# Quantised layers by halves of the columns, a sum of weights beside the power, and one GpSimd multiplication moved

## Chip, cores and metric

The kernel runs on the 8 cores of one Trainium2 chip, one batch row of 100 tokens on each. The metric is the device time of the slowest core, in microseconds. TensorE multiplies matrices (its weight loads are shown as an engine of their own, PEld), VectorE (DVE), ScalarE (ACT) and GpSimd (POOL) do the rest, and SyncE (SP) issues the DMAs.

## What is computed

A decoder of two layers runs over `x` (8, 100, 512) with a context of 722 rows: time mixing, cross attention, a mixture of eight experts, retention, a second cross attention, each with a layer norm before it and a residual around it. The last part, which the change is about, is a chain of six quantised linear layers with low-rank additions:

```python
def _dequant(q, scale):
    w = q.astype(jnp.float32) / 7.5 - 1.0
    return w * jnp.repeat(scale, GROUP, axis=1)

def _qlora_linear(x, q, scale, bias, la, lb):
    w = _dequant(q, scale)
    base = jnp.einsum('btd,od->bto', x, w) + bias
    lora = jnp.einsum('btr,or->bto', jnp.einsum('btd,rd->btr', x, la), lb)
    return base + lora

h = x                                  # x is layer-normed first
for blk in range(3):
    i0, i1 = (2 * blk, 2 * blk + 1)
    y = _qlora_linear(h, qweights[i0], scales[i0], biases[i0], lora_a[i0], lora_b[i0])
    y = _layernorm(y, ln_gamma[blk], ln_beta[blk])
    y = jax.nn.gelu(y, approximate=False)
    y = _qlora_linear(y, qweights[i1], scales[i1], biases[i1], lora_a[i1], lora_b[i1])
    h = y + h
return h                               # and is added to x
```

## The kernel before

Each engine has its own program, and counting semaphores order them. Weights stream through a ring of seven slots of 1 MB (`ring`, four chunks of 128 rows by 512 columns each). `STREAM` lists the blocks in the order in which SyncE loads them; `load_block` waits until the earlier block in that slot is used up (`AFTER`), and SyncE takes the blocks strictly in this order, so a block that waits holds all behind it. The stream ends with six pairs: the integer levels `("q", i)`, one DMA (L195), and the scales `("scale", i)`, four DMAs of 256 KB each (L200), in which eight rows are each spread over sixteen partitions. The slot of scales 3 is that of scales 2, free once the weights of layer 2 are made (`m.free[self.s[i]] = self.weighted(i)`); levels 4 and scales 4 go into slots of the attention's output weights; levels 5 into that of scales 3.

The class `Quantised` holds the six layers. GpSimd makes the weights of layers 0, 1, 2, 4 and 5 in `weight_pool`: it subtracts 7.5 from the levels (L1493) and multiplies by the scales (L1496). VectorE makes those of layer 3 (`OWN`) in `weight` (L1487), between its work for layers 0 and 1. For each layer TensorE forms the product of the low-rank factors in PSUM banks 4 to 7 (`delta`, L1535, four matmuls), and VectorE adds it to the weights chunk by chunk (`add`, L1527, four operations, semaphore `f_sum`); the layer itself is then four matmuls of 100 tokens by 512 columns (L1565), one for each chunk, into one PSUM bank, where the bias already is (L1545). A float32 matmul appears in the trace as two passes, so that four are x8. Even layers: VectorE's `norm` takes statistics of the bank (L214, L216, L218), GpSimd raises the variance to the power -0.5 (`inverse_deviation`, L226), VectorE normalises (L220); TensorE transposes the result in four pieces (L238), ScalarE applies GELU in four (L1583), and the odd layer's matmuls follow. Odd layers: VectorE adds the bank to `u` (L1606), TensorE transposes, ScalarE copies (L1579), and the next even layer follows. `keep_warm` issues unit products (L232) while TensorE waits.

GpSimd's queue in this part is written out by hand:

```python
for i in range(ffn.OWN):
    ffn.weight_pool(pool, own, i)
inverse_deviation(m, pool, 8)
inverse_deviation(m, pool, 9)
ffn.weight_pool(pool, own, 4)
inverse_deviation(m, pool, 10)
ffn.weight_pool(pool, own, 5)
inverse_deviation(m, pool, 11)
```

Power 8 belongs to the norm ahead of layer 0, and 9, 10 and 11 to the norms behind layers 0, 2 and 4.

Of the kernel before, what the change touches and what calls it, by code (L numbers as in the profile page):

```python
# [19 lines left out]
P = 128  # L20
B, S, C = 8, 100, 512
KC = C // P
# [100 lines left out]
class Core:  # L123


    def __init__(self, nc, ctx, d):
# [7 lines left out]
        self.xn = sb("xn", [S, C])  # L134
        self.stat = sb("stat", [S, 6])
        self.mv = sb("mv", [S, 2])
# [74 lines left out]
def norm(m, dve, own, src, dst, eps=EPS):  # L211

    m.norms += 1
    own(dve.bn_stats(m.stat[:, :], src))  # L214
    own.settle()
    own(dve.bn_aggr(m.mv[:, :], m.stat[:, :]))  # L216
    own.settle()
    dve.tensor_scalar(m.mv[:, 1:2], m.mv[:, 1:2], eps, None, ALU.add).then_inc(m.sem("norm_var"), 1)  # L218
    dve.wait_ge(m.sem("norm_rstd"), m.norms)
    return dve.tensor_scalar(dst, src, m.mv[:, 0:1], m.rstd[:, 0:1], ALU.subtract, ALU.mult)  # L220

# [635 lines left out]
class Attention:  # L857
# [52 lines left out]
    def ready(self):  # L910

        return self.sem("clip" if self.clip else "exp")
# [510 lines left out]
class Quantised:  # L1423

    HALF = 7.5
    Y_BANK, T_BANK, D_BANK = 0, 3, 4

# [88 lines left out]

    def add(self, dve, i):  # L1520

        m = self.m
        dve.wait_ge(*self.weighted(i))
        dve.wait_ge(m.sem("f_delta"), i + 1)
        for k in range(KC):
            w = m.slot(self.q[i])[:, k]
            dve.scalar_tensor_tensor(w, m.ps[:, self.D_BANK + k, :], self.HALF, w, ALU.mult, ALU.add).then_inc(m.sem("f_sum"), 1)  # L1527

    def delta(self, pe, i):
        m = self.m  # L1530
        if i > 0:
            pe.wait_ge(m.sem("f_sum"), KC * i)
# [5 lines left out]
    def bank(self, i):  # L1538
        return self.m.ps[0:S, self.Y_BANK + i % 3, :]

    def tensor(self, pe):
        m = self.m

        def biases(i):
            pe.matmul(self.bank(i), self.own_layer[:, i, :], self.bias, start=True, stop=False)  # L1545
# [5 lines left out]
        keep_warm(m, pe, self.Y_BANK + 1, 7)  # L1551
        for i in range(LAYERS):
            even = i % 2 == 0
            if even:
                pe.wait_ge(m.sem("f_h"), i // 2 + 1)
                to_channels(m, pe, m.xn if i == 0 else m.u, self.T_BANK).then_inc(m.sem("f_turn"), 1)
                pe.wait_ge(m.sem("f_xt"), i // 2 + 1)
            else:
                pe.wait_ge(m.sem("f_norm"), i // 2 + 1)
                to_channels(m, pe, m.xn, self.T_BANK).then_inc(m.sem("f_turn"), 1)  # L1560
# [12 lines left out]

    def scalar(self, act):
        m = self.m
        for i in range(LAYERS):
            act.wait_ge(m.sem("f_turn"), i + 1)
            if i % 2 == 0:
                act.activation(m.xt[:, :, :], turned(m, self.T_BANK), ACT.Copy).then_inc(m.sem("f_xt"), 1)  # L1579
            else:  # L1580
                for k in range(KC):
                    g = (i // 2) * KC + k
                    act.activation(m.xt[:, k, :], m.ps[:, self.T_BANK, k * S:(k + 1) * S], ACT.Gelu, scale=m.col("gamma", g),  # L1583
                                   bias=m.col("beta", g)).then_inc(m.sem("f_gelu"), 1)

    def vector(self, dve, own):

        m = self.m
        norm(m, dve, own, m.x[:, :], m.xn[:, :]).then_inc(m.sem("f_h"), 1)
        self.add(dve, 0)  # L1590
        dve.wait_ge(m.sem("f_h"), 1)
        own(dve.tensor_copy(m.u[:, :], m.xn[:, :]))
        own.settle()
        for i in range(LAYERS):
            bank = self.bank(i)
            dve.wait_ge(m.sem("f_mm"), i + 1)
            if i % 2 == 0:
                norm(m, dve, own, bank, m.xn[:, :], EPS * self.HALF ** 2).then_inc(m.sem("f_norm"), 1)
                self.add(dve, i + 1)
                if i == 0:  # L1600
                    self.weight(dve, self.OWN)
                if i == LAYERS - 2:
                    own(dve.tensor_tensor(m.x[:, :], m.x[:, :], m.u[:, :], ALU.add))
                    own.settle()
            elif i < LAYERS - 1:
                dve.scalar_tensor_tensor(m.u[:, :], bank, 1 / self.HALF, m.u[:, :], ALU.mult, ALU.add).then_inc(m.sem("f_h"), 1)  # L1606
                self.add(dve, i + 1)
                dve.wait_ge(m.sem("f_h"), i // 2 + 2)
            else:
                dve.scalar_tensor_tensor(m.x[:, :], bank, 1 / self.HALF, m.x[:, :], ALU.mult, ALU.add).then_inc(m.sem("f_out"), 1)  # L1610


def build(nc, d):
    with ExitStack() as ctx:
# [40 lines left out]
        with nc.Block() as block:  # L1655

            @block.sync
            def _(sp):
# [12 lines left out]
                for b in range(RING, len(STREAM)):  # L1671
# [9 lines left out]
                    if b == AT["scale", 1]:  # L1681
                        ffn.sync_bias(sp)
                sp.wait_ge(m.sem("f_out"), 1)
                sp.dma_start(d["out"], m.x[:, :]).then_inc(m.sem("store"), 16)
                sp.wait_ge(m.sem("store"), 16)

# [69 lines left out]
            def _(pool):  # L1756
# [34 lines left out]
                ffn.weight_pool(pool, own, 4)  # L1791
                inverse_deviation(m, pool, 10)
                ffn.weight_pool(pool, own, 5)
                inverse_deviation(m, pool, 11)
# [98 lines left out]
```

## Time and profile before

| | us |
|---|---|
| median of 3 runs (lowest, highest) | 485.49 (482.76, 486.56) |
| profiled execution, its own time | 486.01 |
| its span, slowest core (core 4) | 484.2 |
| spans of the eight cores | 479.6 to 484.2 |
| TensorE busy | 462.3 (95%) |
| VectorE busy | 327.5 (68%) |
| ScalarE busy | 281.5 (58%) |
| GpSimd busy | 172.7 (36%) |

The span reaches from the first to the last instruction of a core; the execution's own time is 1.8 us more. A busy share is an average over all stages. The quantised layers are the last 46 us of the span, and there the order of waits counts, not the shares.

### The profile page before, as it was taken

The numbers are of one execution on the slowest core, as the hardware profiler recorded it, in microseconds if no ns is written. First come the engines' busy times: TensorE is split into PE (matmuls) and PEld (weight loads), VectorE is DVE, ScalarE is ACT, GpSimd is POOL, SyncE is SP. The second block draws the span as 40 slices with busy tenths as digits, with TensorE's granted clock in tenths as the row PEclk, the third lists the DMA queues.
The fourth block names the chain that finished last, engine by engine and source line by source line (L and its number), as shares of the span: only waits on it lengthen the run. The fifth ranks groups of instructions, "written<-read, shape, count | busy, mean of one in ns | idle before, by whom it ended". The sixth has DMA issues, their size and how long they took to land.

```text
span 484.2 us, 6928 instructions; the slowest of 8 cores (479.6 to 484.2 us)
## 1 busy us (share of the span) xinstructions
PE 462.3 (95%) x2693; PEld 326.4 (67%) x2693; DVE 327.5 (68%) x424; ACT 281.5 (58%) x368; POOL 172.7 (36%) x71
## 2 busy tenths in 40 slices
PE   5999999899999999999999999987999999999996
PEld 5874566367777777777777777767898886664332
DVE  4595872798289898999999999772022125635754
ACT  1353674677299888888888889823143316631111
POOL 1000002900005575756574657400002323830880
PEclk9999999999999999999999999998999999999999
DMA  7995694060399999999999999999164207635310
GB/s 206 311 341 203 210 312 173 26 235 3 105 309 344 324 332 334 351 330 351 339 332 334 333 343 346 337 335 213 47 248 187 88 0 204 232 101 163 101 73 17
DMA packets 19532, 111.08 MB, mean 229 GB/s; under 512 B 2312, under 2 KB 3336, under 8 KB 7724
## 3 DMA queue, kind: packets, MB, share of 16 engines
q1 hardware_dynamic: 19500, 110.63, 69.1%
q8 instruction: 22, 0.36, 0.4%
q14 instruction: 10, 0.08, 0.1%
HBM read 110.42 MB, written 0.20 MB: 228 GB/s over the span
## 4 chain that ended last, share of the span: by engine, by line
PE 78%; DMA 8%; DVE 5%; ACT 4%; POOL 3%; issue 2%; POOLq 0%; DVEq 0%; ACTq 0%
PE ps L491 31%; PE ps L825 8%; PE ps L251 6%; PE ps L822 6%; PE ps L937 4%; PE ps L964 4%; DMA ring<-in_kv 4%; DMA ring<-in_w 3%; PE ps L951 3%; PE ps L1565 3%; PE ps L238 3%; PE ps L260 3%; PE ps L1186 2%; PE ps L232 1%; ACT pairs L468 1%
## 5 line engine op out<-in xcount | busy, mean ns | idle before, releaser
L476 DVE TENSOR_TENSOR pairs<-ring,pairs 128x2048 fp32r<-128x2048 f32 x67 | 160.4, 2402 | 20.8 <-ACT pairs L468 19.8
L468 ACT ACTIVATE pairs<-ring 128x2048 fp32r<-128x2048 f32 x70 | 133.6, 1913 | 9.5 <-PE ps L491 6.5
L631 POOL TENSOR_TENSOR hp<-hg,hp 128x400 fp32r<-128x400 f32 x29 | 82.4, 2842 | 80.1 <-ACT hp L565 80.1
L491 PE MATMUL ps<-pairs,hp 128*100 128x512 f32 x432 | 107.7, 398 | 1.6 <-DVE hp L573 1.5
L491 PE MATMUL ps<-pairs,xp 128*100 128x512 f32 x396 | 97.2, 394 | 0.0
L491 PEld LDWEIGHTS ps<-pairs,hp 128*100 128x100 f32 x432 | 68.2, 165 | 27.5 <-DVE hp L573 3.4
L491 PEld LDWEIGHTS ps<-pairs,xp 128*100 128x100 f32 x396 | 64.9, 164 | 26.4 <-issue 0.5
L226 POOL TENSOR_TENSOR rstd<-mv,power 100x1 f32<-100x1 f32 x11 | 6.1, 555 | 187.8 <-DVE mv L218 187.8
L1080 DVE TENSOR_SCALAR_CACHE_REDUCE pr<-ps 100x724 f32<-100x724 f32 (+1 forms) x32 | 27.9, 908 | 13.2 <-PE ps L937 13.2
L1493 POOL TENSOR_SCALAR ring<-ring 128x2048 f32<-128x2048 int32 x5 | 26.9, 5371 | 19.1 <-DMA ring<-in_qw 18.9
L540 ACT ACTIVATE hs<-ps 100x512 f32<-100x512 f32 x36 | 21.5, 597 | 13.2 <-PE ps L491 12.6
L1496 POOL TENSOR_TENSOR ring<-ring 128x2048 f32<-128x2048 f32 x5 | 22.8, 4563 | 9.7 <-DMA ring<-in_scales 9.2
L937 PE MATMUL ps<-kt,qh 64*100 64x361 f32 (+2 forms) x128 | 23.4, 483 | 2.4 <-DVE pr L1080 2.4
L848 ACT ACTIVATE vv<-ps 128x512 f32<-128x512 f32 (+1 forms) x18 | 10.7, 592 | 25.8 <-PE ps L825 25.8
L1565 PE MATMUL ps<-ring,xt 128*100 128x512 f32 x48 | 22.1, 602 | 3.4 <-ACT xt L1583 1.6
L1036 ACT ACTIVATE pr<-pr,nmax 100x722 f32<-100x722 f32 x16 | 14.3, 894 | 17.5 <-DVE pr L1080 17.5
L251 PE MATMUL ps<-xt,ring 128*128 128x100 f32 x160 | 20.1, 290 | 2.8 <-ACT xt L1399 2.8
L251 PEld LDWEIGHTS ps<-xt,ring 128*128 128x128 f32 x160 | 19.8, 206 | 3.9 <-ACT xt L1399 3.1
L1023 ACT ACTIVATE pt<-ps 128x500 f32<-128x500 f32 (+1 forms) x40 | 17.6, 482 | 7.9 <-PE ps L951 7.8
L964 PEld LDWEIGHTS ps<-pt,vv 128*32 128x32 f32 (+1 forms) x384 | 16.7, 123 | 7.9 <-ACT pt L1023 7.2
L232 PE MATMUL ps<-ident 128*128 128x128 f32 x112 | 17.6, 320 | 4.3 <-DMA ident<-in_ident 4.3
L964 PE MATMUL ps<-pt,vv 128*32 128x100 f32 (+1 forms) x384 | 19.7, 251 | 1.5 <-ACT pt L1023 1.4
(202 smaller groups left out, 675.4 us busy)
## 6 DMA issues: line engine op xcount, KB each, us to landing
ring<-in_w SPq DMA_DIRECT2D x85, 1024.0 KB, 12.4
ring<-in_qw SPq DMA_DIRECT2D x6, 1024.0 KB, 7.2
ring<-in_scales SPq DMA_DIRECT2D x24, 256.0 KB
ring<-in_kv SPq DMA_DIRECT2D x6, 768.0 KB, 15.7
lb<-in_lora_b SPq DMA_DIRECT2D x4, 384.0 KB, 15.8
ctx_t<-in_ctx SPq DMA_DIRECT2D x1, 543.0 KB, 12.5
ctx_t<-in_ctx SPq DMA_DIRECT2D x1, 540.0 KB, 17.1
bo_row<-in_bo SPq DMA_DIRECT2D x2, 200.0 KB
```

Of the source, the lines that this page charges most:

```text
L251: last = pe.matmul(m.ps[:, bank, c * S:(c + 1) * S], m.slot(b)[:, k, c * P:(c + 1) * P], src[:, k, :], start=k == 0, stop=k == KC - 1)
L468: ins = act.activation(self.pair(i)[:, 0, part], m.slot(self.raw[i])[:, part], ACT.Copy)
L476: eng.tensor_tensor(self.pair(i)[:, 1], m.slot(self.raw[i]), self.pair(i)[:, 0].bitcast(F32), ALU.subtract).then_inc(self.split(i)[0], 1)
L491: last = pe.matmul(self.m.ps[0:S, bank, :], src[:, a, k, :], w[:, b, k, :], start=start and k == 0 and a == b, stop=stop and k == KC - 1 a ...
L631: pool.tensor_tensor(self.hp[:, t % 2, 1], self.hg[:, t % 2], self.hp[:, t % 2, 0].bitcast(F32), ALU.subtract).then_inc(self.sem("h_low"), 1)
L822: last = pe.matmul(m.ps[:, bank, 0:part.stop - part.start], w[pw][:, k, c * P:(c + 1) * P], ctx[pc][:, k, part], start=first, stop=final)
L825: last = pe.matmul(m.ps[0:self.rows(j), bank, :], ctx[pc][:, k, j * P:j * P + self.rows(j)], w[pw][:, k, :], start=first, stop=final)
L937: last = pe.matmul(self.scores(j)[:, n, 0:part.stop - part.start], self.qh[rows, p, :], self.kv.kt[rows, c, part], start=True, stop=True)
L964: last = pe.matmul(m.ps[r:r + D, self.value_bank(p), c * S:(c + 1) * S], self.kv.vv[:, k, self.head(p, j), :], self.pt[:, j * KVC + k, :], ...
L1080: dve.tensor_scalar(to, self.scores(j), least, None, op, ALU.min, accum_out=self.nmax(p, j)).then_inc(self.sem("scores"), 1)
L1493: own(pool.tensor_scalar(q, q.bitcast(I32), 7.5, None, ALU.subtract))
L1565: last = pe.matmul(self.bank(i), m.xt[:, k, :], m.slot(self.q[i])[:, k, :], start=False, stop=k == KC - 1)
```

## The change

1. Every result of a layer is made in two halves of 256 columns, each in its own PSUM bank, by its own matmuls and with its own semaphore value. Statistics, normalisation, the addition to `u` and the last addition go by halves; transposes follow in pairs, and ScalarE's copy is split in two. The store of the output is two DMAs.
2. Behind even layers, and ahead of layer 0, VectorE does the first sum of the next layer's weights (chunk 0) between handing the variance to GpSimd and waiting for the power. For layers 2 and 4 the sum of chunk 0 is itself split in two.
3. Bias products are issued at other places, and `keep_warm` runs with 5 and 3 unit products instead of 7 and 4.
4. In GpSimd's queue the multiplication by the scales of layer 2 moves behind power 8. `places()` and `STREAM` stay as they are.

```diff
+def norm_halves(m, dve, own, halves, ready, eps, meanwhile):
+
+    m.norms += 1
+    for h, half in enumerate(halves):
+        dve.wait_ge(*ready(h))
+        own(dve.bn_stats(m.stat[:, h], half))
+    own.settle()
+    own(dve.bn_aggr(m.mv[:, :], m.stat[:, :, :].rearrange("s h n -> s (h n)")))
+    own.settle()
+    dve.tensor_scalar(m.mv[:, 1:2], m.mv[:, 1:2], eps, None, ALU.add).then_inc(m.sem("norm_var"), 1)
+    meanwhile()
+    dve.wait_ge(m.sem("norm_rstd"), m.norms)
+
+
+def normed(m, dve, dst, src):
     return dve.tensor_scalar(dst, src, m.mv[:, 0:1], m.rstd[:, 0:1], ALU.subtract, ALU.mult)
...
-    def weight_pool(self, pool, own, i):
+    def centred_pool(self, pool, own, i):
         m = self.m
         m.wait_block(pool, self.q[i])
         q = m.slot(self.q[i])
         own(pool.tensor_scalar(q, q.bitcast(I32), 7.5, None, ALU.subtract))
+
+    def scaled_pool(self, pool, own, i):
+        m = self.m
+        q = m.slot(self.q[i])
         m.wait_block(pool, self.s[i])
...
+        for k in range(lo, hi):
+            for cols in self.COLS if k == 0 and self.split(i) else (slice(0, C),):
+                w = m.slot(self.q[i])[:, k, cols]
+                dve.scalar_tensor_tensor(w, m.ps[:, self.D_BANK + k, cols], self.HALF, w, ALU.mult, ALU.add).then_inc(m.sem("f_sum"), 1)
...
+            src = m.u if even and i > 0 else m.xn
+            for h in range(2):
+                pe.wait_ge(m.sem("f_h" if even else "f_norm"), 2 * (i // 2) + h + 1)
+                for k in range(h * KC // 2, (h + 1) * KC // 2):
+                    last = pe.transpose(self.turned(i, k), src[:, k * P:(k + 1) * P], m.ident[0:S, 0:S])
+                last.then_inc(m.sem("f_turn"), 1)
+            if even and i > 0:
+                biases(i)
             for k in range(KC):
                 if not even:
                     pe.wait_ge(m.sem("f_gelu"), KC * (i // 2) + k + 1)
-                pe.wait_ge(m.sem("f_sum"), KC * i + k + 1)
-                last = pe.matmul(self.bank(i), m.xt[:, k, :], m.slot(self.q[i])[:, k, :], start=False, stop=k == KC - 1)
-            last.then_inc(m.sem("f_mm"), 1)
+                elif k % 2 == 0:
+                    pe.wait_ge(m.sem("f_xt"), 2 * (i // 2) + k // 2 + 1)
+                for h, cols in enumerate(self.COLS):
+                    pe.wait_ge(m.sem("f_sum"), self.summed(i, k, h))
+                    last = pe.matmul(self.result(i, h), m.xt[:, k, :], m.slot(self.q[i])[:, k, cols], start=False, stop=k == KC - 1)
+                    if k == KC - 1:
+                        last.then_inc(m.sem("f_mm"), 1)
             if i + 1 < LAYERS:
                 self.delta(pe, i + 1)
             if even:
-                for b in range(i + 1, min(i + 3, LAYERS)):
-                    biases(b)
-                keep_warm(m, pe, self.T_BANK, 4)
+                keep_warm(m, pe, self.bank(i + 1, 0), 3)
+                biases(i + 1)
...
             if i % 2 == 0:
-                norm(m, dve, own, bank, m.xn[:, :], EPS * self.HALF ** 2).then_inc(m.sem("f_norm"), 1)
-                self.add(dve, i + 1)
+                norm_halves(m, dve, own, halves, ready(i), EPS * self.HALF ** 2, lambda: self.add(dve, i + 1, 0, 1))
+                applied(halves, "f_norm")
+                self.add(dve, i + 1, 1, KC)
...
                 for i in range(ffn.OWN):
-                    ffn.weight_pool(pool, own, i)
+                    ffn.centred_pool(pool, own, i)
+                    if i < ffn.OWN - 1:
+                        ffn.scaled_pool(pool, own, i)
                 inverse_deviation(m, pool, 8)
+                ffn.scaled_pool(pool, own, ffn.OWN - 1)
                 inverse_deviation(m, pool, 9)
```

## Rows read from the trace of the kernel before

**Rows 1.** First line of the page: the slowest core, and all cores' spans.
```profile
span 484.2 us, 6928 instructions; the slowest of 8 cores (479.6 to 484.2 us)
```

**Rows 2.** Timeline, core 4, layers 1 to 3: start us, us, engine, line, count, idle.
```profile
451.22 2.72 DVE L1487 SCALAR_TENSOR_TENSOR ring<-ring 128x2048 f32<-128x2048 int32 x1
...
453.67 1.14 PE L1535 MATMUL ps<-lb,la_t 32*128 32x512 f32 x8
...
453.86 0.68 DVE L1606 SCALAR_TENSOR_TENSOR u<-ps,u 100x512 f32<-100x512 f32 x1
...
454.74 0.56 PE L238 MATMUL ps<-ident,u 100*128 100x100 f32 x4
454.95 2.48 DVE L1527 SCALAR_TENSOR_TENSOR ring<-ps,ring 128x512 f32<-128x512 f32 x4 [0.41 <-PE ps L1535]
455.34 0.51 ACT L1579 ACTIVATE xt<-ps 128x400 f32<-128x400 f32 x1 [4.35 <-PE ps L238]
...
455.90 3.68 PE L1565 MATMUL ps<-ring,xt 128*100 128x512 f32 x8 [0.59 <-ACT xt L1579]
...
459.68 0.70 DVE L214 BATCH_NORM_STATS2 stat<-ps 100x6 f32<-100x512 f32 x1 [2.25 <-PE ps L1565]
...
460.86 0.57 POOL L226 TENSOR_TENSOR rstd<-mv,power 100x1 f32<-100x1 f32 x1 [2.54 <-DVE mv L218]
...
461.46 0.81 DVE L220 TENSOR_SCALAR xn<-ps,mv,rstd 100x512 f32<-100x512 f32 x1 [0.68 <-POOL rstd L226]
...
462.33 0.56 PE L238 MATMUL ps<-ident,xn 100*128 100x100 f32 x4
462.93 1.41 ACT L1583 ACTIVATE xt<-ps,par 128x100 f32<-128x100 f32 x4 [7.08 <-PE ps L238]
...
463.42 3.68 PE L1565 MATMUL ps<-ring,xt 128*100 128x512 f32 x8 [0.53 <-ACT xt L1583]
```

**Rows 3.** Timeline of GpSimd, core 4: product of layer 2, powers, first step of layer 4.
```profile
423.78 4.55 POOL L1496 TENSOR_TENSOR ring<-ring 128x2048 f32<-128x2048 f32 x1
440.19 0.57 POOL L226 TENSOR_TENSOR rstd<-mv,power 100x1 f32<-100x1 f32 x1 [11.85 <-DVE mv L218]
...
448.15 5.38 POOL L1493 TENSOR_SCALAR ring<-ring 128x2048 f32<-128x2048 int32 x1
...
474.22 0.56 POOL L226 TENSOR_TENSOR rstd<-mv,power 100x1 f32<-100x1 f32 x1 [2.66 <-DVE mv L218]
```

**Rows 4.** Timeline of SyncE's queue: scales 3, levels 4, scales 4.
```profile
428.36 2.52 SPq L200 DMA_DIRECT2D ring<-in_scales  x4
433.31 0.33 SPq L195 DMA_DIRECT2D ring<-in_qw  x1
438.28 2.52 SPq L200 DMA_DIRECT2D ring<-in_scales  x4
```

**Rows 5.** Windows: five engines' busy us (count), then clock, DMA share, GB/s.
```profile
428.00:430.00 2.00, 2.00 (x29) 1.73 (x26) 1.11 (x3) 1.00 (x3) 0.34 (x1) 1.00 0.09 11
434.00:438.40 4.40, 4.40 (x39) 2.18 (x41) 1.06 (x3) 0.77 (x2) 0.00 (x0) 1.00 0.94 317
441.00:447.40 6.40, 5.81 (x26) 2.39 (x25) 4.06 (x9) 1.79 (x2) 0.00 (x0) 1.00 0.50 161
459.00:464.20 5.20, 4.67 (x26) 2.32 (x25) 3.77 (x8) 1.27 (x4) 3.25 (x2) 1.00 0.53 202
```

**Rows 6.** Groups by form (mean ns of one), then one timeline row of TensorE.
```profile
L1517 DVE COPY la_t<-ps 128x256 f32<-128x256 f32 x1 | 0.4, 414 | 0.0
...
L1023 ACT ACTIVATE pt<-ps 128x200 f32<-128x200 f32 x16 | 5.3, 334 | 0.0
...
20.88 3.84 PE L822 MATMUL ps<-ctx_t,ring 128*128 128x362 f32 x12
```

**Rows 7.** TensorE after its one long idle: timeline row, then a window (clock).
```profile
333.06 5.11 PE L251 MATMUL ps<-xt,ring 128*128 128x100 f32 x29 [2.78 <-ACT xt L1399]
...
333.50:336.80 3.30, 3.30 (x18) 0.50 1.08 221
```

More of the change, by code:

```diff
@@ L1524, in add, with split, summed @@
         dve.wait_ge(m.sem("f_delta"), i + 1)
-        for k in range(KC):
-            w = m.slot(self.q[i])[:, k]
-            dve.scalar_tensor_tensor(w, m.ps[:, self.D_BANK + k, :], self.HALF, w, ALU.mult, ALU.add).then_inc(m.sem("f_sum"), 1)
+        for k in range(lo, hi):
+            for cols in self.COLS if k == 0 and self.split(i) else (slice(0, C),):
+                w = m.slot(self.q[i])[:, k, cols]
+                dve.scalar_tensor_tensor(w, m.ps[:, self.D_BANK + k, cols], self.HALF, w, ALU.mult, ALU.add).then_inc(m.sem("f_sum"), 1)
+    def split(self, i):
+        return i % 2 == 0 and i > 0
+    def summed(self, i, k, h):
+        return sum(KC + self.split(n) for n in range(i)) + k + 1 + (self.split(i) and (k > 0 or h == 1))
     def delta(self, pe, i):
@@ L1544, in biases @@
         def biases(i):
-            pe.matmul(self.bank(i), self.own_layer[:, i, :], self.bias, start=True, stop=False)
+            for h, cols in enumerate(self.COLS):
+                pe.matmul(self.result(i, h), self.own_layer[:, i, :], self.bias[:, cols], start=True, stop=False)
         self.delta(pe, 0)
@@ L1576, in scalar, with ready, applied @@
         for i in range(LAYERS):
[L1577 to L1581, printed above, removed]
+            for h in range(2):
+                act.wait_ge(m.sem("f_turn"), 2 * i + h + 1)
+                part = slice(h * KC // 2, (h + 1) * KC // 2)
+                if i % 2 == 0:
+                    of = m.ps[:, self.bank(i + 1, h), 0:KC // 2 * S].rearrange("p (k s) -> p k s", s=S)
+                    act.activation(m.xt[:, part, :], of, ACT.Copy).then_inc(m.sem("f_xt"), 1)
+                    continue
+                for k in range(part.start, part.stop):
                     g = (i // 2) * KC + k
-                    act.activation(m.xt[:, k, :], m.ps[:, self.T_BANK, k * S:(k + 1) * S], ACT.Gelu, scale=m.col("gamma", g),
-                                   bias=m.col("beta", g)).then_inc(m.sem("f_gelu"), 1)
+                    act.activation(m.xt[:, k, :], self.turned(i, k), ACT.Gelu, scale=m.col("gamma", g), bias=m.col("beta", g)
+                                   ).then_inc(m.sem("f_gelu"), 1)
     def vector(self, dve, own):
         m = self.m
-        norm(m, dve, own, m.x[:, :], m.xn[:, :]).then_inc(m.sem("f_h"), 1)
-        self.add(dve, 0)
-        dve.wait_ge(m.sem("f_h"), 1)
+        def ready(i):
+            return lambda h: (m.sem("f_mm"), 2 * i + h + 1)
+        def applied(halves, done):
+            for cols, half in zip(self.COLS, halves):
+                normed(m, dve, m.xn[:, cols], half).then_inc(m.sem(done), 1)
+        own.settle()
+        halves = [m.x[:, cols] for cols in self.COLS]
+        norm_halves(m, dve, own, halves, lambda h: (m.sem("f_factor"), 2), EPS, lambda: self.add(dve, 0, 0, 1))
+        applied(halves, "f_h")
+        self.add(dve, 0, 1, KC)
+        dve.wait_ge(m.sem("f_h"), 2)
         own(dve.tensor_copy(m.u[:, :], m.xn[:, :]))
@@ L1604, in vector @@
                     own.settle()
-            elif i < LAYERS - 1:
-                dve.scalar_tensor_tensor(m.u[:, :], bank, 1 / self.HALF, m.u[:, :], ALU.mult, ALU.add).then_inc(m.sem("f_h"), 1)
+                continue
+            to, done = (m.u, "f_h") if i < LAYERS - 1 else (m.x, "f_out")
+            for h, cols in enumerate(self.COLS):
+                dve.wait_ge(*ready(i)(h))
+                dve.scalar_tensor_tensor(to[:, cols], halves[h], 1 / self.HALF, to[:, cols], ALU.mult, ALU.add).then_inc(m.sem(done), 1)
+            if i < LAYERS - 1:
                 self.add(dve, i + 1)
-                dve.wait_ge(m.sem("f_h"), i // 2 + 2)
-            else:
-                dve.scalar_tensor_tensor(m.x[:, :], bank, 1 / self.HALF, m.x[:, :], ALU.mult, ALU.add).then_inc(m.sem("f_out"), 1)
+                dve.wait_ge(m.sem("f_h"), i + 3)
 def build(nc, d):
@@ L1682, in _ @@
                         ffn.sync_bias(sp)
[L1683 to L1685 removed]
+                for h, cols in enumerate(ffn.COLS):
+                    sp.wait_ge(m.sem("f_out"), h + 1)
+                    sp.dma_start(d["out"][:, cols], m.x[:, cols]).then_inc(m.sem("store"), 16)
+                sp.wait_ge(m.sem("store"), 32)
             @block.tensor
```

42 lines of the change are left out of this document (22 added, 20 removed).

## The prediction

> **What bounds the kernel now.** I read the spans of the cores first: all eight lie within 5 us of each other [rows 1], and the timeline of GpSimd looks the same on each from the last attention on, so core 4 (the slowest) may stand for all. Then I read the chain of waits and the timeline of the six quantised layers, which begin where the attention's output is added and end with the store: the last 46 us. Nothing before them is edited except one GpSimd multiplication.
>
> In this stretch no engine is full. The reader is to follow one hand-over after the other in [rows 2]: the eight matmul passes of a layer (455.90, 3.68 us), then statistics on VectorE (459.68), the power on GpSimd (460.86), the normalisation (461.46, 0.81), four transposes (462.33), GELU (462.93), the next layer's matmuls (463.42). After an odd layer the chain is shorter, but TensorE first does the next layer's low-rank products (L1535, 453.67, 1.14 us), and the transposes of `u` start behind them, at 454.74, though `u` was there at 454.54. GpSimd has slack: it waits 2.66 us for the last variance and had waited 2.54 for the one before [rows 2, 3]. SyncE's queue matters too: it issues the scales of layer 3 at 428.36, in the moment when GpSimd's product for layer 2 ends (423.78 + 4.55 = 428.33), because they go into that product's slot; the levels of layer 4 follow at 433.31 and its scales at 438.28 [rows 3, 4].
>
> **The held multiplication.** After the change this product stands behind the power of the first norm (440.19), which two half statistics in place of one put off by some 0.05. It begins at 440.9 and ends at 445.45. SyncE takes its blocks strictly in order, so everything behind is held as well: four scale DMAs of layer 3 at 445.5 (2.52 us of issue), the levels of layer 4 at 448.05 (before: 433.31), its scales from 448.4 (before: 438.28). The levels are wanted by GpSimd at 448.15 [rows 3], and GpSimd, waiting for them, also has the power of layer 2 in its queue behind both products of layer 4.
>
> When do they land? Scales alone keep half of the DMA engines busy: share 0.53 and 202 GB/s, which is 1.05 MB in 5.2 us; or 0.50 and 161 GB/s, 6.4 us. With levels the share is 0.94 and 317 GB/s [rows 5]. So the two blocks share engines, and the half of the levels (0.52 MB) that goes by the scales' engines comes after them: 1.7 us of start (issued at 428.36, and hardly any traffic before 430) + 5.2 + 2.6 = 9.5 us after the first issue. Before, the pair took 10.0 us, from 428.36 to 438.4, with the levels issued later. I take 9.5: the levels land at 455.0. Bounds: 453.15 if they need only the 5.1 us from their own issue that they needed before (433.31 to 438.4), 456.8 if all goes at the slower rate (1.7 + 6.4 + 3.2). The Trainium skill (DMA: Bandwidth & Descriptors, "Queues, rings and completion order") says that descriptors of one ring are consumed in ring order; by that rule the landing is the later one, 455.0, and the half share of the scales agrees.
>
> GpSimd then converts from 455.0 to 460.4 (5.38). Layer 4's scales need another 5.2 to 6.4 us behind the levels and land about 460.7; the product takes 4.6 (4.55 in [rows 3]) and ends at 465.3. Only then comes the power of layer 2: 465.35 instead of 460.86, **+4.5 us** (bounds +2.6 and +7.0).
>
> Would it be wanted sooner? VectorE weighs layer 3 by itself and needs its scales, landed at 445.5 + 1.7 + 5.2 = 452.4; 2.72 us more [rows 2] is 455.1, and `u` of layer 1 stands behind that. Layer 2's matmuls then start about 456.6, end at 460.3, and the variance is there near 461.3. So the stall of VectorE lies wholly inside that of GpSimd and is not added; GpSimd decides by 4 us. The second round does not stall again: layer 5's levels are issued about 455.5, land before 463, and GpSimd, from 466.0, needs 10.1 us, to about 476.1; the last variance comes 12 us after the power of layer 2, at 477.5.
>
> **The halves.** All gains up to layer 2's variance are swallowed by that stall. Behind it:
> Norm to matmul in layer 3: now 461.46 to 463.42, 1.96 us. After: the first half of the normalisation. A VectorE copy of 256 PSUM columns takes 414 ns [rows 6] against 684 for the like work on 512 (`u`, [rows 2]), 0.27 less; so 0.81 becomes 0.54. Then 0.06 of hand-over, 0.35 from the start of two transposes to GELU (four take 0.60, at 0.125 each), 0.49 from GELU to the matmul as now: 1.44. **-0.5**, and the same in layer 5, **-0.5**. The second half runs alongside: its transposes end before the first matmul.
> Into layer 4: transposes still wait for the low-rank products, so halving `u` gives nothing. Two transposes and a 200-column ACT copy (334 ns [rows 6], against 0.51) give 0.31 + 0.04 + 0.33 + 0.06 = 0.74 where 454.74 to 455.90 was 1.16; the two bias products moved here fill the wait. The sum of weights for k = 1 comes 0.1 later since k = 0 is split. **-0.35**.
> Statistics: the second half ends 0.27 sooner. But the first sum of the next weights now stands before the wait for the power, and it needs the low-rank products: they end 1.06 us after the matmuls and VectorE starts 0.14 later (454.81 to 454.95 [rows 2]); at 0.60 us each the sum is done 1.8 us after the matmuls. The normalisation started 461.46 - 459.58 = 1.88 after them. So only **-0.05** in layer 4; bounds 0 and -0.27.
> Last addition, of `u`'s kind, 0.68 to 0.41: **-0.25**; the store, now two DMAs whose issue takes 0.33 each, ends with its second half [rows 4].
> Matmuls: a pass of 512 columns has a pitch of 0.43 us; 12 passes of 362 columns take 3.84, a pitch of 0.31, still in proportion [rows 6]. Sixteen half passes cost at most 0.05 per layer more: **+0.1**. Fewer unit products (L232, 8 passes to 6) lie beside the power and are worth nothing either way; without that cover they would be -0.25 each. If halves do not scale, the gains here halve.
> Sum: -0.5 - 0.5 - 0.35 - 0.05 - 0.25 + 0.1 = **-1.55** (bounds -0.8 and -2.0).
>
> **The clock.** TensorE would stand idle from about 462.3 to 466.5, 4 us. The one idle of 2.78 us in this trace (330.28 to 333.06) was followed by 3.3 us of granted clock 0.50, the 1.2 GHz level [rows 7]. So I add one such dip; much of it falls into layer 3's transposes, the wait for GELU and the matmuls: **+1.4** (bounds 0 and 1.7, half of 3.3). The Trainium skill (TensorE: Matmul & The Clock Gate, "The HAM clock gate") likewise has a quiet TensorE fall to half clock; the dip in the trace agrees.
>
> Total: +4.5 - 1.55 + 1.4 = +4.35 us. Against the profiled execution's 486.01 (span 484.2 and 1.8 around it) that is 490.4; against the median of 485.49 it is 489.8, which I forecast.
>
> **The rivals.**
> *Forecast*, stall and dip: 489.8, chance 0.50, its own range 487.8 to 491.8.
> *Stall without dip*: the next stage of TensorE may begin before the clock falls. 485.49 + 4.5 - 1.55 = 488.4, chance 0.20.
> *Loads in time* (the other side): the held loads are early enough. For that the levels must be there by about 449.3, since without the stall the power of layer 2 is wanted at some 459.4, 10.1 us later. Against it: SyncE issues them only at 448.05, and they never took less than 5 us. For it: only that GpSimd's product might start or run much sooner than its 4.55 us. Then every gain counts: entry -0.5 (half normalisation, half copy, layer 0's sum already done), three norms -0.55 each, two entries -0.35, end -0.25, matmuls +0.2: -2.9, so 482.6. Chance 0.15.
> *Slow stream*: scales, levels and scales back to back at the 161 GB/s of [rows 5]: +7.0 - 1.55 + 1.7 = +7.15, plus a second dip before layer 2, where TensorE is idle 2 us: 492.6 to 494. Chance 0.15.
>
> **How the numbers follow.** About 1%, 4.9 us, is what a measurement of this kernel tells from no change; the line to slower is 490.3. Slower: all of the slow stream (0.15) and a little under half of the forecast (0.23), 0.38. Faster by over 1% is below 480.6, 2 us under the best case: 0.05. Within: 0.57. The range 482.5 to 494 reaches from the loads in time to the slow stream.
>
> **What would show it.** Scale DMAs (L200) issued right after GpSimd's product near 445.5 and levels (L195) 2.5 us later; GpSimd idle before its conversion of layer 4, released by the levels' DMA; the power of layer 2 starting directly behind a product, not behind a variance; TensorE idle near 4 us before layer 3's transposes, followed by a granted clock of 0.5. Norm to matmul should read 1.45 and not 1.96. If GpSimd waits for variances as before, the step of the queue is wrong and the time falls below 485. If the levels land before 453, the stall is mis-sized.

## The result and the profile after

| | before | after |
|---|---|---|
| median of 4 runs (lowest, highest), us | 484.2 (482.76, 486.56) | 495.24 (494.19, 496.0) |
| profiled execution, its span | 486.01, 484.2 | 494.19, 492.4 |
| last stage, eight cores | 45.9 to 46.0 | 54.1 to 59.7 |

The changed kernel takes 1.0233 times as long (95% interval 1.0204 to 1.0263), 11 us more, where 4.35 more was forecast. 489.8 was forecast and 494.0 was the top of the range, so the prediction was wrong. Ratios, here and below, leave out executions in which the cores of one or both dies ran at a lower clock and took some per cent longer; the medians in the table of the experiments leave none out. "Last stage" is, here and below, the time from the addition to `x` behind the attention (L1227 before, L1245 after) to the end of a core's span. It is the better measure, since the cores of one execution reach it 4 to 5 us apart (433.67 to 438.28 before, 431.88 to 435.74 after).

The page of the kernel after, its first line and the granted clock in 40 slices, answer to [rows 1]:

```profile
span 492.4 us, 7041 instructions; the slowest of 8 cores (487.6 to 492.4 us)
...
PEclk9999999999999999999999999999999999978768
```

This is core 4. Its clock falls twice in the last stage, and it does not come back in full. The windows of core 4, then of core 0 (us, then busy us and count of TensorE, its weight loads, VectorE, ScalarE and GpSimd; granted clock, DMA share, GB/s):

```profile
438.50:444.50 6.00, 4.32 (x12) 3.03 (x13) 3.98 (x6) 1.95 (x3) 1.38 (x1) 0.50 0.28 87
...
446.00:449.00 3.00, 3.00 (x20) 1.52 (x18) 2.26 (x7) 0.00 (x0) 0.55 (x1) 1.00 1.07 240
450.00:455.00 5.00, 4.99 (x20) 3.36 (x24) 4.40 (x6) 0.94 (x3) 0.30 (x1) 0.81 0.50 171
...
465.50:472.00 6.50, 3.84 (x11) 2.56 (x12) 2.79 (x5) 1.41 (x4) 6.42 (x3) 0.50 0.25 89
472.00:492.00 20.00, 17.48 (x77) 10.72 (x75) 9.46 (x20) 1.98 (x6) 5.98 (x3) 0.81 0.03 10
```

```profile
465.50:472.00 6.50, 4.00 (x11) 2.71 (x12) 2.79 (x5) 1.42 (x4) 6.42 (x3) 0.50 0.36 121
472.00:489.00 17.00, 14.60 (x76) 9.16 (x75) 9.33 (x20) 1.98 (x6) 5.81 (x3) 1.00 0.04 12
```

All cores fall to 0.50, the 1.2 GHz level, twice: between 437.8 and 440.8, and again between 465.0 and 468.2. Cores 0 to 3 return to 1.00 both times. Cores 4 to 7 return to 1.00 after the first fall, drop to 0.81 at about 449.4, and come back only to 0.81 after the second. Now the timeline of core 4, from the first norm to the end (start, us, engine, line, count, idle before); it answers to [rows 2, 3, 4]:

```profile
434.85 0.57 POOL L244 TENSOR_TENSOR rstd<-mv,power 100x1 f32<-100x1 f32 x1 [18.48 <-DVE mv L232]
435.39 4.49 POOL L1521 TENSOR_TENSOR ring<-ring 128x2048 f32<-128x2048 f32 x1
435.45 4.90 DVE L238 TENSOR_SCALAR xn<-x,mv,rstd 100x256 f32<-100x256 f32 x2
439.91 2.52 SPq L200 DMA_DIRECT2D ring<-in_scales  x4
440.08 0.93 PE L1601 MATMUL ps<-ident,xn 100*128 100x100 f32 x4 [4.53 <-DVE xn L238]
441.11 5.58 PE L1612 MATMUL ps<-ring,xt 128*100 128x256 f32 x16
442.47 0.46 SPq L195 DMA_DIRECT2D ring<-in_qw  x1
442.97 5.56 SPq L200 DMA_DIRECT2D ring<-in_scales  x4
...
451.72 2.29 DVE L1508 SCALAR_TENSOR_TENSOR ring<-ring 128x2048 f32<-128x2048 int32 x1 [0.44 <-DMA ring<-in_scales]
454.70 5.37 POOL L1514 TENSOR_SCALAR ring<-ring 128x2048 f32<-128x2048 int32 x1 [6.49 <-DMA ring<-in_qw]
...
462.43 4.50 POOL L1521 TENSOR_TENSOR ring<-ring 128x2048 f32<-128x2048 f32 x1 [2.35 <-DMA ring<-in_scales]
466.88 0.57 POOL L244 TENSOR_TENSOR rstd<-mv,power 100x1 f32<-100x1 f32 x1
467.49 0.99 DVE L238 TENSOR_SCALAR xn<-ps,mv,rstd 100x256 f32<-100x256 f32 x2 [4.20 <-POOL rstd L244]
468.08 1.04 PE L1601 MATMUL ps<-ident,xn 100*128 100x100 f32 x4 [4.16 <-DVE xn L238]
469.21 5.62 PE L1612 MATMUL ps<-ring,xt 128*100 128x256 f32 x16
...
485.17 4.46 PE L1612 MATMUL ps<-ring,xt 128*100 128x256 f32 x16
489.21 0.88 DVE L1669 SCALAR_TENSOR_TENSOR x<-ps,x 100x256 f32<-100x256 f32 x2 [2.28 <-PE ps L1612]
```

Two things are to be seen. The path that was forecast is there: product (435.39), scales 3 and levels 4 issued behind it, GpSimd idle 6.49 us for the levels and 2.35 for the scales, and the power of layer 2 (466.88) directly behind a product and not behind a variance. Beside it stands a row that no step of the prediction had: two half normalisations ahead of layer 0 take 4.90 us together, from the moment in which GpSimd's product starts to half a microsecond after it ends (435.39 + 4.49 = 439.88, and 435.45 + 4.90 = 440.35).

The chain of waits tells which of the two sets the end. From the first norm on (start, us, what):

```profile
435.42 4.47 POOL ring L1521
...
439.91 0.62 SPq L200
...
447.94 14.41 DMA ring<-in_scales
...
462.43 4.50 POOL ring L1521
466.93 0.54 POOL rstd L244
```

It runs through the loads. VectorE's 4.90 us are not on it.

### The profile page after: what moved, and what is told of

Read it like the earlier page. It is cut to its first block, busy times and chain, and to the rows that moved or that the text cites. A ratio compares the mean times of both kernels' runs of the same rounds, so it can differ in the third digit from the quotient of the medians.

```text
span 492.4 us, 7041 instructions; the slowest of 8 cores (487.6 to 492.4 us)
## 1 busy us (share of the span) xinstructions
PE 467.8 (95%) x2737; PEld 335.7 (68%) x2737; DVE 333.4 (68%) x437; ACT 281.7 (57%) x371; POOL 172.6 (35%) x71
## 4 chain that ended last, share of the span: by engine, by line
PE 72%; DMA 9%; issue 5%; POOL 5%; DVE 4%; ACT 3%; SPq 2%; ACTq 0%; DVEq 0%; POOLq 0%
PE ps L509 35%; PE ps L843 8%; PE ps L840 6%; PE ps L269 6%; DMA ring<-in_scales 5%; DMA ring<-in_kv 3%; PE ps L1612 3%; PE ps L278 3%; POOL ring L1521 3%; PE ps L256 3%; PE ps L955 2%; PE ps L982 2%; SPq L200 2%; PE ps L969 1%; POOL ring L1514 1%
## 5 line engine op out<-in xcount | busy, mean ns | idle before, releaser
L1098 DVE TENSOR_SCALAR_CACHE_REDUCE pr<-ps 100x724 f32<-100x724 f32 (+1 forms) x32 | 27.9, 908 | 13.2 <-PE ps L955 13.2
L558 ACT ACTIVATE hs<-ps 100x512 f32<-100x512 f32 x36 | 21.5, 598 | 14.0 <-PE ps L509 13.4
L1612 PE MATMUL ps<-ring,xt 128*100 128x256 f32 x96 | 29.1, 470 | 0.4
L1521 POOL TENSOR_TENSOR ring<-ring 128x2048 f32<-128x2048 f32 x5 | 22.6, 4523 | 13.2 <-DMA ring<-in_scales 13.0
L1612 PEld LDWEIGHTS ps<-ring,xt 128*100 128x100 f32 x96 | 19.4, 209 | 8.4 <-ACT xt L1633 1.0
L256 PEld LDWEIGHTS ps<-ident,hs 100*128 100x128 f32 x144 | 16.3, 140 | 6.0 <-issue 0.6
L269 PE MATMUL ps<-xt,ring 128*128 128x100 f32 x160 | 18.5, 276 | 1.8 <-ACT xt L1417 1.8
```

Of the source, the lines that this page charges most:

```text
L256: last = pe.transpose(m.ps[:, bank, k * S:(k + 1) * S], src[:, k * P:(k + 1) * P], m.ident[0:S, 0:S])
L269: last = pe.matmul(m.ps[:, bank, c * S:(c + 1) * S], m.slot(b)[:, k, c * P:(c + 1) * P], src[:, k, :], start=k == 0, stop=k == KC - 1)
L1612: last = pe.matmul(self.result(i, h), m.xt[:, k, :], m.slot(self.q[i])[:, k, cols], start=False, stop=k == KC - 1)
```

## The experiments

Three theories stood after this. **Loads**: the product moved behind the first norm makes the loads late, and they alone set the end. **Port**: GpSimd's product, a 128x2048 operation from SBUF to SBUF, keeps VectorE from reading and writing SBUF, so that the norm ahead of layer 0 waits for it; this costs even if no load is late. **Clock**: what is beyond the waits is the price of TensorE's idle stretches. All ratios below are to the kernel before, run beside it on the same chip.

| run | median us | ratio (95%) | last stage, eight cores |
|---|---|---|---|
| halves without the held product | 483.19 | 0.9947 (0.9921, 0.9974) | 42.7 to 43.0 |
| the held product alone | 497.9 | 1.0239 (1.0191, 1.0288) | 57.3 to 59.9 |
| loads put ahead | 488.81 | 1.0068 (1.0045, 1.0091) | 48.4 to 49.4 |
| product behind the norm | 498.18 | 1.0252 (1.0203, 1.0301) | 55.5 to 58.8 |
| both of these | 490.96 | 1.0170 (1.0138, 1.0201) | 51.7 to 55.0 |
| more unit products | 493.72 | 1.0221 (1.0194, 1.0247) | 52.2 to 59.1 |
| the changed kernel again | 494.98 | 1.0256 (1.0238, 1.0273) | 56.3 to 59.4 |
| sum after the norm | 480.2 | 0.9944 (0.9927, 0.9961) | 42.6 to 42.8 |
| loads ahead, clock kept | 490.93 | 1.0109 (1.0060, 1.0159) | 46.95 to 47.1; 52.1 to 52.4 |
| the loads alone late | 497.86 | 1.0243 (1.0200, 1.0286) | 53.2 to 57.0 |

**Halves without the held product.**

```diff
                 for i in range(ffn.OWN):
                     ffn.centred_pool(pool, own, i)
-                    if i < ffn.OWN - 1:
-                        ffn.scaled_pool(pool, own, i)
+                    ffn.scaled_pool(pool, own, i)
                 inverse_deviation(m, pool, 8)
-                ffn.scaled_pool(pool, own, ffn.OWN - 1)
```

> The changed kernel with GpSimd's multiplication for layer 2 back in its old place, ahead of power 8; all the halves stay. Theory (the held multiplication alone causes the loss, by the normalisation that waits for it, by the late loads, and by the clock that falls in both gaps): every one of these is gone, the halves' gains of some 2.9 us remain, ratio to before 0.993 to 0.996. Rival (the halves themselves lose, by their extra operations): the time stays above before. Norm to matmul should read 1.5 us and not 1.96, and the granted clock stays at 1.00 in the quantised layers.

It hit. Core 6, the norm ahead of layer 0, then norm and matmuls of layers 2 and 3:

```profile
440.53 0.73 DVE L238 TENSOR_SCALAR xn<-x,mv,rstd 100x256 f32<-100x256 f32 x2
...
459.11 0.57 POOL L244 TENSOR_TENSOR rstd<-mv,power 100x1 f32<-100x1 f32 x1 [1.81 <-DVE mv L232]
459.95 0.99 DVE L238 TENSOR_SCALAR xn<-ps,mv,rstd 100x256 f32<-100x256 f32 x2
```

The same two instructions take 0.73 and not 4.90 us when GpSimd is free. The kernel before, core 4, had one of 512 columns there:

```profile
440.79 0.55 DVE L220 TENSOR_SCALAR xn<-x,mv,rstd 100x512 f32<-100x512 f32 x1 [0.69 <-POOL rstd L226]
```

The matmuls of layer 3 begin at 461.46 on core 6, so norm to matmul is 1.51 us where it was 1.96 [rows 2]; sixteen half passes take 3.70, where eight whole ones took 3.68. The last stage is 3.1 us shorter than before, and on all cores the clock stays at 1.00 until the last matmuls are done.

**The held product alone**, in the kernel before (`weight_pool` of layer 2, between its two operations; power 8 leaves its old place, which the cut does not show).

```diff
     def weight_pool(self, pool, own, i):
         own(pool.tensor_scalar(q, q.bitcast(I32), 7.5, None, ALU.subtract))
+        if i == self.OWN - 1:
+            inverse_deviation(m, pool, 8)
         m.wait_block(pool, self.s[i])
```

> The kernel before, with only the multiplication for layer 2 moved behind power 8. Theory: the normalisation ahead of layer 0 takes about 5 us in place of 0.55, the levels of layer 4 land some 6 us late, both with a fall of the granted clock; in all 11 to 14 us over before, ratio 1.023 to 1.03, more than the full change by the 3 us that the halves give. Rival (the hold is harmful only together with the halves): within 3 us of before.

As expected, the whole loss is in this one move: 1.0239, with no halves at all. Core 7 shows the same collision; VectorE's one operation of 512 columns took 0.55 us before:

```profile
438.69 4.71 DVE L220 TENSOR_SCALAR xn<-x,mv,rstd 100x512 f32<-100x512 f32 x1 [0.69 <-POOL rstd L226]
```

Its GpSimd, the held product and then the wait for the levels of layer 4:

```profile
438.62 4.50 POOL L1498 TENSOR_TENSOR ring<-ring 128x2048 f32<-128x2048 f32 x1
...
457.30 5.37 POOL L1493 TENSOR_SCALAR ring<-ring 128x2048 f32<-128x2048 int32 x1 [5.81 <-DMA ring<-in_qw]
```

**Loads put ahead.** SyncE takes levels 4 and scales 4, whose slots are free, before scales 3, whose slot the held product still uses.

```diff
-                for b in range(RING, len(STREAM)):
+                order = [b for b in range(RING, len(STREAM)) if b != AT["scale", 3]]
+                order.insert(order.index(AT["scale", 4]) + 1, AT["scale", 3])
+                for b in order:
```

> The changed kernel, in which SyncE takes the levels and scales of layer 4 ahead of the scales of layer 3, so that they don't wait for the held multiplication. The stall of GpSimd for the levels (5.4 us on core 0) goes; that of the normalisation (4.9 us) stays. Theory of two causes: 5 to 8 us under the changed kernel, ratio to before 1.007 to 1.013. If the loads were the only cause: ratio 0.995. If they were of no account beside the normalisation: ratio 1.02.

GpSimd no longer waits for any load (its conversion of layer 4 starts 0.09 us behind the power), and more than half of the loss against the halves alone is gone in the ratio (1.0233 - 0.9947 = 0.029, of which 0.012 is left). What is left is the collision with the fall of the clock that it brings, 48.9 - 42.8 = 6.1 us of stage. Core 3:

```profile
441.62 4.90 DVE L238 TENSOR_SCALAR xn<-x,mv,rstd 100x256 f32<-100x256 f32 x2
446.43 1.87 DVE L1553 SCALAR_TENSOR_TENSOR ring<-ps,ring 128x512 f32<-128x512 f32 x3
```

4.90 - 0.73 = 4.2 us are the wait, and the matmuls of layer 0 behind it, in the dip of the clock, take 5.02 to 5.79 us on the eight cores instead of 3.70.

**Product behind the norm.** GpSimd waits for both halves of the first norm before it multiplies.

```diff
                 inverse_deviation(m, pool, 8)
+                pool.wait_ge(m.sem("f_h"), 2)
                 ffn.scaled_pool(pool, own, ffn.OWN - 1)
```

> The changed kernel, in which GpSimd waits for both normalised halves before the held multiplication, so that the two do not run at once. Theory (a VectorE operation that reads and writes SBUF only cannot run beside this multiplication): the normalisation takes some 0.8 us for both halves, and layer 0 starts 4 us sooner, but the loads of layers 3 and 4 are 1 us later than in the changed kernel, so that the stall before layer 3 grows by about as much as was won: within 3 us of the changed kernel, ratio to before 1.015 to 1.025. If the long normalisation had another cause (its form, the sum ahead of it) it stays at 4.9 us.

The halves of the norm are 0.73 us together again, so the collision is what stretched them. But the ratio, 1.0252, is just above the 1.025 that was expected at most. Core 5, VectorE, then GpSimd:

```profile
440.18 0.73 DVE L238 TENSOR_SCALAR xn<-x,mv,rstd 100x256 f32<-100x256 f32 x2
...
442.63 3.17 DVE L1652 COPY u<-xn 100x512 f32<-100x512 f32 x1
...
457.53 2.29 DVE L1508 SCALAR_TENSOR_TENSOR ring<-ring 128x2048 f32<-128x2048 int32 x1 [7.05 <-DMA ring<-in_scales]
```

```profile
440.99 4.52 POOL L1521 TENSOR_TENSOR ring<-ring 128x2048 f32<-128x2048 f32 x1 [0.85 <-DVE xn L238]
...
459.79 5.37 POOL L1514 TENSOR_SCALAR ring<-ring 128x2048 f32<-128x2048 int32 x1 [12.14 <-DMA ring<-in_qw]
```

Now the copy of `u` runs into the product (3.17 us, not 0.41, ending 0.3 after it), and GpSimd waits 12.14 us for the levels. Without the collision nothing is won: the loads set the end, and here they are issued later still.

**Both of these edits.**

> The changed kernel with both mends at once and the multiplication still held: SyncE takes layer 4's blocks ahead of the scales of layer 3, and GpSimd waits for the normalised halves before the multiplication. Theory (the hold costs through these two things and the clock only): the time is that of the kernel without the hold, plus the copy of u that still waits for the multiplication (3.2 us in place of 0.4, of which some 0.5 reaches the chain); ratio to before 0.994 to 1.001. Rival (a third cost of the hold, such as GpSimd's later queue): 1.005 or more.

This missed: 1.0170, in the range of the rival. It is 4.0 us under the changed kernel on the same chip (490.96 against 494.98), but nothing is gained over the loads put ahead alone (1.0068). Scales 3 are the last of the three blocks in both. Without the collision of the norm VectorE comes to them some 5.5 us sooner, and now has to wait for them. Core 6:

```profile
450.27 4.79 DVE L1508 SCALAR_TENSOR_TENSOR ring<-ring 128x2048 f32<-128x2048 int32 x1 [4.63 <-DMA ring<-in_scales]
```

```profile
448.42 4.50 POOL L1521 TENSOR_TENSOR ring<-ring 128x2048 f32<-128x2048 f32 x1
```

VectorE waits 4.63 us for them, and then weighs layer 3 in 4.79 us, since it meets GpSimd's next product: the remaining 2.65 us of that product and its own 2.29 are 4.94. TensorE is idle meanwhile, and its clock falls to 0.50 on all eight cores. In addition cores 6 and 7, with the longest stages (55.0 and 54.9), fell to 0.81.

**More unit products**, to keep TensorE's clock up in the two gaps of the changed kernel.

```diff
-        keep_warm(m, pe, self.bank(1, 0), 5)
+        keep_warm(m, pe, self.bank(1, 0), 20)
...
-                keep_warm(m, pe, self.bank(i + 1, 0), 3)
+                keep_warm(m, pe, self.bank(i + 1, 0), 24 if i == 2 else 3)
```

> The changed kernel with more unit products, 20 instead of 5 ahead of layer 0 and 24 instead of 3 behind layer 2, so that TensorE is busy through both gaps. Theory: the granted clock stays at 1.00 through layers 0 and 3; what layer 0 wins (1.4 us) is swallowed by the stall for the levels, what layer 3 wins (1.4 to 2.7 us) counts: 1.4 to 3 us under the changed kernel, and another 3 us on a core whose clock stood at 0.81, should that level follow from the gaps. Rival (the clock is of no account): the same time as the changed kernel, within 0.5 us.

Only in part. The first gap stays at 1.00 (layer 0's matmuls take 3.70 on all cores), but cores 0 and 1 drop to 0.81 behind layer 0, cores 2, 3 and 7 fall to 0.50 in a gap ahead of layer 2 that the edit did not fill, and the stages of the cores lie 7 us apart. The median is 1.3 us under that of the changed kernel on the same chip (493.72 against 494.98), a little less than expected, and the two intervals overlap. Cores 4, 5 and 6 kept 1.00 up to the last layer and still needed 52.2 to 54.3 us, 9.4 to 11.5 more than the halves alone: there the loss is in the waits, not in the clock.

```profile
core 0: 493.7 us, clock 0.979
...
core 4: 483.7 us, clock 1.000
```

**The changed kernel again**, with no edit.

> The changed kernel once more, so that the other runs here can be compared with it on one chip: ratio to before 1.020 to 1.027. If the granted clock of 0.81 in four cores belongs to the kernel it is there again; if it belongs to the chip of the first comparison it isn't, and the ratio falls to about 1.015 to 1.018.

The ratio is as expected, and the 0.81 is no accident of one execution or of one chip: here cores 2 to 7 had it, with 56.3 to 59.4 us of stage, and cores 0 and 1, at 1.00 between the dips, had 56.3 and 56.8.

**Sum after the norm**: the first experiment, and the first sum of the odd layers' weights stands behind the normalisation again, as before.

```diff
-                norm_halves(m, dve, own, halves, ready(i), EPS * self.HALF ** 2, lambda: self.add(dve, i + 1, 0, 1))
+                norm_halves(m, dve, own, halves, ready(i), EPS * self.HALF ** 2, lambda: None)
...
-                self.add(dve, i + 1, 1, KC)
+                self.add(dve, i + 1)
```

> The changed kernel without the hold, and behind layers 0, 2 and 4 the first sum of weights stands after the normalisation again, not beside the power. Theory: beside the power this sum waits for the low-rank products and sets the start of the normalisation, 1.8 us after the matmuls; without it that start goes by the power, at 1.6 us, so 0.2 us each, 0.6 in all: ratio to before 0.992 to 0.994 where the kernel without the hold had 0.9947. Rival (the sum beside the power helps, because it takes work out of the stretch behind the normalisation): 0.995 to 0.998, with the matmuls of layers 1, 3 and 5 waiting for sums.

The norm starts 0.2 us sooner, 1.6 instead of 1.8 behind the matmuls, but then the next matmuls wait 0.3 us for the sum. The ratio, 0.9944, falls between what was expected (0.994 at most) and the rival (0.995 at least), and the stage is some 0.1 us shorter, so the place of the first sum is worth next to nothing. This and the first experiment are the best versions, about 0.55% faster than before.

**Loads ahead, clock kept**: the reordered loads, and 20 unit products ahead of layer 0.

> Layer 4's blocks ahead of the scales of layer 3 (as in e3_loads_ahead, where only the wait of the normalisation is left), and 20 unit products instead of 5 ahead of layer 0, so that TensorE is busy while the normalisation waits. Theory: the granted clock stays at 1.00, layer 0's matmuls take 3.7 us and not 5.1 to 5.8, its low-rank products and transposes lose nothing, and since no later stall swallows it, it is 1.5 to 2.1 us under e3_loads_ahead; from the addition to x to the end some 47 us instead of 48.9. Rival (the clock costs nothing here): 48.9.

The time as a whole missed: 1.0109, above the 1.0068 of the reordered loads alone. Four cores did as expected, with a stage of 46.95 to 47.1 us, 1.9 less than with the reordered loads alone. Cores 0, 1, 6 and 7 fell to 0.81 after layer 0, and lost 5.2. Layer 1's matmuls on core 2, then the window behind them on core 0:

```profile
449.58 3.70 PE L1612 MATMUL ps<-ring,xt 128*100 128x256 f32 x16
```

```profile
437.00:446.00 9.00, 7.69 (x58) 6.03 (x58) 8.53 (x11) 1.00 (x3) 5.05 (x2) 1.00 0.37 120
...
455.00:485.00 30.00, 29.72 (x135) 18.30 (x134) 18.08 (x36) 3.95 (x12) 16.72 (x6) 0.81 0.20 70
```

Core 0 had no dip to 0.50 before it fell to 0.81. So a dip is not needed for the 0.81, and the rate of 0.81 costs more (5.2) than the dip that the unit products took away (1.9).

**The loads alone late.** The first experiment (no held product), and SyncE waits for layer 0's matmuls before it issues scales 3.

```diff
                 for b in range(RING, len(STREAM)):
+                    if b == AT["scale", 3]:
+                        sp.wait_ge(m.sem("f_mm"), 1)
```

> The kernel without the hold, in which only SyncE waits, for the first half of layer 0's result, before it issues the scales of layer 3 and what is behind them: the loads are as late as with the hold, some 7 us after the addition to x, and nothing waits for GpSimd's multiplication. Theory of two overlapping costs: the port costs 6.1 us from the addition to the end (e3_loads_ahead, 48.9 against 42.8); the loads, which there have another 4 us less of cover, cost by themselves 10 to 13 us, 53 to 56 us from the addition to the end, ratio to before 1.015 to 1.022. If the two costs simply add (13.0 in all, 6.1 of it the port) the loads cost 7 us: 50 us, ratio 1.009.

With no collision at all, late loads alone, with the two dips of the clock that they bring, cost 10 to 14 us of stage (42.8 to between 53.2 and 57.0). That is the stage that was expected, but for the core at 57.0; the ratio, 1.0243, is above the 1.022 that was expected at most. Core 2, the issue of scales 3, VectorE's wait for them, then GpSimd:

```profile
449.22 2.53 SPq L200 DMA_DIRECT2D ring<-in_scales  x4
...
459.55 2.29 DVE L1508 SCALAR_TENSOR_TENSOR ring<-ring 128x2048 f32<-128x2048 int32 x1 [5.34 <-DMA ring<-in_scales]
...
461.89 5.37 POOL L1514 TENSOR_SCALAR ring<-ring 128x2048 f32<-128x2048 int32 x1 [10.75 <-DMA ring<-in_qw]
...
469.19 4.51 POOL L1521 TENSOR_TENSOR ring<-ring 128x2048 f32<-128x2048 f32 x1 [1.92 <-DMA ring<-in_scales]
```

Collision 6.1 and loads 10 to 14 would be 16 to 20 if they added; the changed kernel lost 11.3 to 13.9 against the same 42.8 on cores at 1.00. They overlap: VectorE waits for GpSimd's product while the loads, on which the end hangs, run anyway.

## Why the prediction was wrong

Its path was the right one: the held product, the loads behind it, and GpSimd's waits set the time of layer 3's norm. Its sizes along that path were not. Measured from the addition to `x`, core 4, beside the sum of the prediction (us):

| step | predicted | measured |
|---|---|---|
| addition to `x` to the end of the held product | 7.2 | 7.1 |
| to the levels of layer 4 landed | 9.5 | 14.8 |
| conversion | 5.4 | 5.4 |
| wait for the scales of layer 4 | 0.3 | 2.35 |
| product | 4.6 | 4.5 |
| power of layer 2 to the end | 23.2 | 25.5 (core 0: 22.9) |
| sum | 50.2 | 59.6 |

**The landing of the loads is the term that failed.** "1.7 us of start + 5.2 + 2.6 = 9.5" was 14.8 on core 4 and 13.2 to 15.3 on the eight; even the upper bound, 456.8 or 11.3 us, was too low. Nearly all of it lies in the first two terms, the scales of layer 3. They were to be there 1.7 + 5.2 = 6.9 us after their issue, and core 4 had them after 11.8 (439.91 to 451.72), though they were first in the queue; the levels came 3.0 behind them, where 2.6 was forecast. The run with the loads alone late shows it on all eight cores: scales after 9.4 to 11.8 us, levels 2.3 to 3.5 behind them. The terms came from windows in which one block was on its way, or two issued 5 us apart [rows 5]. In the changed kernel, with levels and scales 4 issued right behind, core 4 moved 150 GB/s at a share of 0.51 (441 to 446), 240 at 1.07 (446 to 449) and 171 at 0.50 (450 to 455). From 441 to 454.7 that is an estimated 2.5 MB, more than the 2.1 of the two blocks, so part of the third block went ahead of the end of the second. The rate of the first stretch is not far from the 167 GB/s at 0.49 of before (430 to 434), but below the 202 that the sum took. Why the first block alone took so long stays open: no run changes only what is issued behind it. The scales of layer 4 were late too: GpSimd waited 2.35 us for them and not 0.3. SyncE needed 5.56 us to issue them on core 4, not 2.52, but that is not the reason, since on core 0 the issue took 2.53 and the wait was 3.0. Together 5.3 + 2.0 = 7.3 us too little. On core 0, at full clock, levels and scales are 13.2 and 3.0, which is 6.4 too little, and its stage is 5.8 longer than forecast (56.0 against 50.2). The rival of the slow stream came nearest, with its low rate and its second dip; its price of 7.15 was still too low, since the stage grew by 10 to 14 on seven of the cores.

**The entry norm.** The prediction had the power ahead of layer 0 "put off by some 0.05", and it gave no term at all to the normalisation behind it, which now stood exactly beside the product. The power came 0.14 us later (2.05 behind the addition, not 1.91), and the normalisation took 4.2 us longer. In the changed kernel this hides behind the loads (putting the product behind the norm won nothing), so it is a step that was wrong but not what moved the time. It would have decided if the loads had been early: the rival of the loads in time, 482.6, was out of reach for a held product, whatever the loads did, as the run with the loads ahead shows (1.0068).

**The stall of VectorE inside GpSimd's** held: the variance of layer 2 was there at 462.07 and its power started at 466.88, so GpSimd decided, by 4.8 us (4 were forecast).

**The halves** held. Forecast was -1.55 behind the power of layer 2; without the held product that stretch is 480.6 - 459.11 = 21.5 us, where it was 484.2 - 460.86 = 23.3 [rows 1, 2]: -1.85. All of it forecast at -2.9 for loads in time, measured at -3.1. Norm to matmul was forecast at 1.44 to 1.45 and is 1.51. In the changed kernel the part up to layer 2's variance is swallowed, as said.

**The clock** was forecast at one dip of 3.3 us worth +1.4. There were two, of 6.8 and 6.9 us on core 0, with 4.53 and 6.02 us of idle. The first costs nothing here (it lies beside the loads) and 1.9 us where they are early. The second costs 22.9 - 21.5 = 1.4 on core 0. That the size came out right is luck: the dip was twice as long as the one that was priced.

**Not foreseen**: the 0.81 on cores 4 to 7, another 2.6 us behind the power of layer 2 (25.5 against 22.9). The slowest core's last stage is 13.7 us longer than before (59.6 - 45.9); its span is only 8.2 longer, since it began that stage 5.5 us sooner (432.80 against 438.28). The cause of the 0.81 stays open. It was seen in five of the seven profiles of halves with the held product (not with the loads put ahead alone, and not with the product behind the norm), on two to six cores, and in none of the other five (before, the halves alone, the held product alone, the sum after the norm, the loads alone late).

## What to carry to other kernels

Where one queue takes loads strictly in order, a held consumer holds everything behind the block that reuses its buffer; price that by a stretch in which the same blocks were issued back to back, and where the trace has none, let the upper bound be far. Before a long GpSimd operation is moved, look at what VectorE does from SBUF to SBUF in its new place: here each such instruction waited for its end. And bring parts of a change on the chip one at a time: here the halves gave 0.5% and one moved instruction cost 2.9% on top.

## What the runs showed of the hardware

- A VectorE `tensor_scalar` or copy from SBUF to SBUF beside GpSimd's 128x2048 product waited for the product's end: 4.90 and 4.71 us instead of 0.73 and 0.55, and 3.17 instead of 0.41. An addition with one source in PSUM did not: 0.74 us for two halves of `u` (core 6 of the halves alone, at 452.83, beside the product of 452.64). The Trainium skill (SBUF — State Buffer, "Who interferes with whom") says that copies and `tensor_scalar` in a two-port mode and GpSimd take the shared port pair as a lock, and that the loser blocks for the whole instruction; by that rule, the traces agree.
- VectorE's operation with both inputs in SBUF (L1508) took 2.29 us alone, and 4.79 beside GpSimd's product (both edits, core 6); on all eight cores of that run its time is the rest of the product plus 2.29 us, within 0.16. Beside GpSimd's subtraction of the same size it took only 2.88 (core 6 of the halves alone, 450.03, in 447.12 to 452.49; the last 0.27 us lay beside the next product). The Trainium skill (SBUF — State Buffer, "Who interferes with whom") says that a VectorE instruction with two SBUF inputs contends with a GpSimd instruction that reads SBUF; a wait for the end of the subtraction would have cost 2.5 us, the measurement is 0.6, and it decides. What the 0.6 is stays open: the operation ended 5.79 us after the start of the subtraction in three kernels, though it began 2.91, 3.07 and 3.26 us after it (halves alone, before, sum after the norm).
- The length of an idle stretch of TensorE did not fix the time at 0.50. In the second dip of the changed kernel 6.02 us of idle went with 6.9 us at 0.50 (core 0), 3.34 with 3.4 (core 2) and 2.56 with 6.8 (core 5); before, 2.78 went with 3.3 [rows 7].
- A granted clock of 0.81 lasted to the end of the program on a part of the cores, in pairs of neighbours: 16 half passes took 4.46 us, not 3.70. On cores 0 and 1 of the run with more unit products, and on cores 0, 1, 6 and 7 of the one with the loads ahead and the clock kept, it came with no fall to 0.50 before it. The Trainium skill (TensorE: Matmul & The Clock Gate, "Seeing it yourself") describes a limiter of peak current that grants a whole die 13/16, which is 0.81. The profile of the changed kernel agrees, with cores 4 to 7; the other profiles differ, with two cores of one die, with two of each, or with six over both.
